# A transformer tower's second attention and output phase in two row bands and visits of four, with weights centred by GpSimd

## The diff under test

In the second attention the values product is cut into two products of 64 rows for the two row bands, whose results go to two banks; the bias products that open the score banks move ahead to the first attention's projections; the queries and keys, the turned scores, the values and the mix get other banks; the first half's transposition, shift and values are issued earlier among the second half's; and the exponential's table is brought right after the first queries. In the third attention the multiplications by cos and sin become one instruction over both. In the output phase the spreading products are issued in groups of four on four row groups, the first expert's product comes ahead of the last two rests' spreads, and the sum of products 4 and 5 moves from VectorE to GpSimd; it is added to the total in halves at the end. The centring of the down weights moves from VectorE to GpSimd, as a halving sum of six adds, a scaling and a subtraction. The diff, cut to its core:

```diff
@@ -222,9 +223,16 @@
+        PAIR_BANKS = (2, 6)
+        QUERY2_BANK, KEY2_BANK = 4, 5
...
-            return PS[:, 4 * g + 2, :].rearrange("q (u k c) -> q u k c", u=2, k=2)[:, :, k]
+            return PS[:, PAIR_BANKS[g]:PAIR_BANKS[g] + 2, 0:HC].rearrange("q s (u k d) -> q u s k d", u=2, k=2)[:, :, :, k]
+        def by_block(t, g):
+            return half(t, g).rearrange("q (u s d) -> q u s d", u=2, s=2)
@@ -246,11 +254,11 @@
-        DOWN_BANKS = (2, 6, 0, 5, 1, 3, 0, 5)
-        REST_SPREAD_BANKS = (0, 5, 1, 3, 1, 3)
+        DOWN_BANKS = (4, 3, 0, 5, 4, 3, 0, 5)
+        REST_SPREAD_BANKS = (0, 5, 2, 6, 1, 3)
...
-        SPREAD_BANKS = (7, 4, 7, 4, 2, 6, 2, 6)
+        SPREAD_BANKS = (7, 1, 7, 1, 2, 6, 1, 6)
@@ -451,42 +460,50 @@
+            def open_scores2(g):
+                for n in range(2):
+                    mm(PS[:, g, 0:HC].rearrange("q (w n) -> q w n", n=N), ident_r[:, :],
+                       bias_parts[:, n].unsqueeze(1).to_broadcast([P, 4, N]), start=(n == 0), stop=(n == 1), skip_group_check=True)
...
-            stay_awake(1, 7)
+            pe.wait_ge(sem("bias_step"), 4)
+            open_scores2(0)
...
+            open_scores2(1)
...
-                mm(PS[:, 4 * g, 0:HC], c("aq"), half(h3, g), start=True, stop=True).then_inc(sem("q2_mm"), 1)
-                mm(PS[:, 4 * g + 1, 0:HC], c("ak"), half(h3, g), start=True, stop=True).then_inc(sem("k2_mm"), 1)
+                mm(PS[:, QUERY2_BANK, 0:HC], c("aq"), half(h3, g), start=True, stop=True).then_inc(sem("q2_mm"), 1)
+                mm(PS[:, KEY2_BANK, 0:HC], c("ak"), half(h3, g), start=True, stop=True).then_inc(sem("k2_mm"), 1)
...
-                    t = tp(PS[:, 4 * g + 1, (u % 2) * P:(u % 2 + 1) * P], s2_shift[:, u * P:(u + 1) * P], ident)
+                    t = tp(PS[:, TURNED2_BANKS[g], (u % 2) * P:(u % 2 + 1) * P], s2_shift[:, u * P:(u + 1) * P], ident)
...
-                for n in range(2):
-                    mm(PS[:, 4 * g, 0:HC].rearrange("q (w n) -> q w n", n=N), ident_r[:, :],
-                       bias_parts[:, n].unsqueeze(1).to_broadcast([P, 4, N]), start=(n == 0), stop=(n == 1), skip_group_check=True)
...
-                        t = mm(PS[r, 4 * g, (w % 4) * N:(w % 4 + 1) * N], q2[r, w * N:(w + 1) * N],
+                        t = mm(PS[r, g, (w % 4) * N:(w % 4 + 1) * N], q2[r, w * N:(w + 1) * N],
...
-                    t = mm(PS[:, 4 * g + 2, (u % 2) * HC:(u % 2 + 1) * HC], h3[:, u * P:(u + 1) * P], values_and_centring,
-                           start=True, stop=True)
+                    for s in range(2):
+                        r = slice(HALF * s, HALF * s + HALF)
+                        t = mm(PS[:, PAIR_BANKS[g] + s, (u % 2) * P:(u % 2 + 1) * P].rearrange("q (k d) -> q k d", k=2), h3[r, u * P:(u + 1) * P],
+                               values_and_centring[r].rearrange("q (k s d) -> q k s d", k=2, s=2)[:, :, s],
+                               start=True, stop=True)
@@ -496,8 +513,8 @@
                             r = slice(HALF * p, HALF * p + HALF)
-                            at = ((u % 2) * 2 + s) * (D + 1)
-                            t = mm(PS[r, 4 * g + 3, at:at + D + 1], p2[r, u, s * HALF:(s + 1) * HALF],
+                            at = HC + (u % 2) * (D + 1)
+                            t = mm(PS[r, PAIR_BANKS[g] + s, at:at + D + 1], p2[r, u, s * HALF:(s + 1) * HALF],
                                    v2[r, 2 * u + s, :], start=True, stop=True)
@@ -508,16 +525,15 @@
             ffn_down("ffn2", 1, 7)
-            pe.wait_ge(sem("bias_step"), 4)
             scores2(0)
             queries_keys2(1)
+            turn2(0)
             pe.wait_ge(sem("v2_centred"), 2)
...
             scores2(1)
-            turn2(0)
             values2(1)
+            mix2(0)
             turn2(1)
-            mix2(0)
             mix2(1)
@@ -689,8 +705,8 @@
-            def spread_routes(e):
-                rows = slice(4 * NE * (e % 4), 4 * NE * (e % 4 + 1))
+            def spread_routes(e, group):
+                rows = slice(4 * NE * group, 4 * NE * (group + 1))
                 mm(PS[:, SPREAD_BANKS[e], :], pick[rows, e, :], route_rows[rows, :], start=True, stop=True)\
@@ -710,40 +726,40 @@
             spread_rests(5, 1)
-            spread_routes(0)
-            spread_routes(1)
             pe.wait_ge(sem("hh_ready"), 2 * CH - 1)
...
             every = slice(0, COLS)
+            expert_down(0, DOWN_BANKS[0], every)
             pe.wait_ge(sem("hh_ready"), 2 * CH)
-            expert_down(0, DOWN_BANKS[0], every)
-            pe.wait_ge(sem("rests_out"), 2)
             spread_rests(2, 0)
             spread_rests(3, 1)
+            spread_routes(0, 2)
+            pe.wait_ge(sem("rests_out"), 1)
+            spread_routes(1, 3)
+            pe.wait_ge(sem("rests_out"), 2)
             expert_down(1, DOWN_BANKS[1], every)
-            pe.wait_ge(sem("routes_out"), 2)
-            spread_routes(2)
-            spread_routes(3)
             pe.wait_ge(sem("rest_weighted"), 1)
             expert_down(2, DOWN_BANKS[2], every)
-            pe.wait_ge(sem("rest_weighted"), 2)
+            pe.wait_ge(sem("routes_out"), 2)
+            pe.wait_ge(sem("rest_weighted"), 4)
+            for e in range(2, 6):
+                spread_routes(e, e - 2)
             expert_down(3, DOWN_BANKS[3], every)
+            pe.wait_ge(sem("expert_weighted"), 1)
+            expert_down(4, DOWN_BANKS[4], every)
             pe.wait_ge(sem("expert_weighted"), 2)
-            spread_routes(4)
-            spread_routes(5)
-            pe.wait_ge(sem("rest_weighted"), 4)
-            expert_down(4, DOWN_BANKS[4], every)
             expert_down(5, DOWN_BANKS[5], every)
             pe.wait_ge(sem("routes_out"), 6)
-            spread_routes(6)
-            spread_routes(7)
+            spread_routes(6, 0)
+            spread_routes(7, 1)
             pe.wait_ge(sem("expert_weighted"), 3)
...
             pe.wait_ge(sem("rests_weighted"), 2)
+            pe.wait_ge(sem("expert_weighted"), 5)
             rests_down(0)
@@ -851,11 +867,13 @@
-                f(half(q2, g), PS[:, 4 * g, 0:HC], ACT.Identity, scale=float(D) ** -0.5, bias=q2_bias[:, :])\
+                f(half(q2, g), PS[:, QUERY2_BANK, 0:HC], ACT.Identity, scale=float(D) ** -0.5, bias=q2_bias[:, :])\
...
+                if g == 0:
+                    bring_table(ACT.Exp)
...
-                f(p2[:, 2 * g:2 * g + 2, :], PS[:, 4 * g + 1, 0:HC].rearrange("q (u n) -> q u n", n=P),
+                f(p2[:, 2 * g:2 * g + 2, :], PS[:, TURNED2_BANKS[g], 0:HC].rearrange("q (u n) -> q u n", n=P),
@@ -1032,6 +1050,18 @@
+            blocks = down_w[:, :].rearrange("q (n d) -> q n d", d=D)
+            pool.wait_ge(sem("down_w_loaded"), 16)
+            pool.wait_ge(sem("k1_dve"), 6)
+            g_.tensor_tensor(down_sums[:, :, :], blocks[:, :, 0:D // 2], blocks[:, :, D // 2:D], ALU.add).then_inc(sem("down_summed"), 1)
+            for n, wide in enumerate((16, 8, 4, 2, 1)):
+                pool.wait_ge(sem("down_summed"), n + 1)
+                g_.tensor_tensor(down_sums[:, :, 0:wide], down_sums[:, :, 0:wide], down_sums[:, :, wide:2 * wide], ALU.add)\
+                    .then_inc(sem("down_summed"), 1)
+            pool.wait_ge(sem("down_summed"), 6)
+            g_.tensor_scalar(down_sums[:, :, 1:2], down_sums[:, :, 0:1], 1.0 / D, None, ALU.mult).then_inc(sem("down_summed"), 1)
+            pool.wait_ge(sem("down_summed"), 7)
+            g_.tensor_tensor(blocks, blocks, down_sums[:, :, 1:2].to_broadcast([P, CH, D]), ALU.subtract).then_inc(sem("down_centred"), 1)
@@ -1096,9 +1126,8 @@
             sum_pair(0, 2)
-            pool.wait_ge(sem("pairs_summed"), 3)
-            pool.wait_ge(sem("experts_summed"), 1)
-            sum_pair(0, 4)
+            pool.wait_ge(sem("expert_weighted"), 6)
+            sum_pair(4, 5)
@@ -1228,11 +1257,6 @@
-                if w == 4:
-                    ve.wait_ge(sem("down_w_loaded"), 16)
-                    block_sums("down", down_w[:, :], DOWN_AT[CH] // D)
-                if w == 5:
-                    less_means("down", down_w[:, :], DOWN_AT[CH] // D).then_inc(sem("down_centred"), 1)
@@ -1267,36 +1291,41 @@
-            keys2(0)
-            ffn2_out(1)
-            keys2(1)
-            for g in range(2):
+            def shift2(g):
...
-                rows = PS[:, 4 * g, 0:HC].rearrange("q (w n) -> q w n", n=N)
+                rows = PS[:, g, 0:HC].rearrange("q (w n) -> q w n", n=N)
...
-            for g in range(2):
+            def values2(g):
...
-                v.tensor_tensor(v2[:, 4 * g:4 * g + 4, 0:D].rearrange("q (u s) d -> q u s d", s=2),
-                                two_products(g, 0).rearrange("q u (s d) -> q u s d", s=2),
+                v.tensor_tensor(v2[:, 4 * g:4 * g + 4, 0:D].rearrange("q (u s) d -> q u s d", s=2), two_products(g, 0),
...
+            keys2(0)
+            ffn2_out(1)
+            shift2(0)
+            keys2(1)
+            values2(0)
+            shift2(1)
```

(63 more changed lines are left out.)

## What the kernel has to compute

```python
h = tok(x, ...)                                        # patch conv, layer norm, ffn, windowed attention, ffn
h = layernorm(h + attn(h, Wq, bq, Wk, bk, Wv, bv, beta))
h = layernorm(h + ffn(h, ...))                         # rotary causal attention, then top-2 of 8 experts
# attn: softmax(Q K^T / sqrt(64) + bias) V, with
bias = sum(beta[n] * cos(2 * pi * abs(i - j) / T) for n, T in enumerate((24.0, 720.0)))
# ffn, its experts:
weights = top2_normalised(softmax(flat @ router_w.T))
for e in range(8):
    hh = silu(flat @ w1[e].T) * (flat @ w3[e].T)       # 170 hidden values
    out = out + weights[:, e:e+1] * (hh @ w2[e].T)
return x + out
```

## Baseline

| what | before |
|---|---|
| time, median of 3 | 118.26 us |
| profiled execution, time and span | 118.35 us and 116.5 us |
| busy share PE, DVE, ACT, POOL | 88%, 71%, 54%, 25% |
| chain of waits by engine | PE 60%, DVE 20%, ACT 6%, DMA 5%, issue 4% |
| second attention's bias products on the chain, first and second half | 0.43 and 0.23 us |
| first and last subtract-and-shift of the second attention on DVE end at | 51.18 and 52.51 us |
| first normed half that leaves the second attention (DVE) starts at | 56.31 us |
| two rotary multiplications by cos and sin (DVE, first half's keys) | 0.76 us |
| GpSimd idle between the masks and the layer norm's variance | 31.82 us |
| one visit of two route spreads on the chain | 0.42 to 0.43 us |
| last down product on the chain ends, the last store's data is ready | 108.03, 114.07 us |

### One profiled run, no edit

How to read it: one execution, slowest core, us unless ns; L and a number is a source line. 1 busy time by engine, 2 the same in 40 slices (tenths; PEclk the granted TensorE clock), 3 DMA queues, 4 the chain that set the end, 5 groups by cost and what they waited for, 6 DMA issues and landing times.

```text
span 116.5 us, 2167 instructions
## 1 busy us (share of the span) xinstructions
PE 102.6 (88%) x818; PEld 66.3 (57%) x822; DVE 82.4 (71%) x175; ACT 63.4 (54%) x123; POOL 29.3 (25%) x60
## 2 busy tenths in 40 slices
PE   5978987999998889999499989799999998999920
PEld 2334545467665645686277767488888874232510
DVE  0001515698999899368778993769589999869991
ACT  5003557775523753277674678377566668455340
POOL 7400025860000000000334074030012341767300
PEclk9999999999999999999999999999999999999995
DMA  3999993000000000000000000000000000000003
GB/s 117 394 393 419 444 402 123 0 0 0 6 0 0 0 3 0 8 0 0 0 0 6 0 0 6 0 0 0 0 0 6 3 0 0 3 0 0 0 0 90
DMA packets 2682, 7.05 MB, mean 61 GB/s; under 512 B 1264, under 2 KB 1392, under 8 KB 2544
## 3 DMA queue, kind: packets, MB, share of 16 engines
q1 hardware_dynamic: 2128, 6.79, 14.8%
q10 hardware_dynamic: 544, 0.13, 0.5%
HBM read 6.66 MB, written 0.26 MB: 59 GB/s over the span
## 4 chain that ended last, share of the span: by engine, by line
PE 60%; DVE 20%; ACT 6%; DMA 5%; issue 4%; POOL 1%; SPq 1%; ACTq 0%
PE PS L672 9%; PE PS L673 9%; PE PS L680 7%; DMA shared_x<-x_dram 5%; DVE top L1184 4%; PE PS L330 4%; PE PS L340 4%; PE PS L540 3%; DVE shifted L1186 2%; PE PS L369 2%; PE PS L305 2%; DVE sq_sums L1124 2%; ACT shared_f L773 2%; PE PS L380 2%; PE PS L488 1%
## 5 line engine op out<-in xcount | busy, mean ns | idle before, releaser
L672 PE MATMUL PS<-xf,up_hi 128*128 128x512 f32 x44 | 17.7, 401 | 0.2 <-DVE xf L1347 0.2
L1399 DVE TENSOR_TENSOR shared_h<-PS,shared_f 128x512 f32<-128x512 f32 x22 | 15.0, 682 | 3.3 <-ACT shared_f L934 2.8
L673 PE MATMUL PS<-xf,up_lo 128*128 128x512 f32 x44 | 17.3, 392 | 0.0
L934 ACT ACTIVATE shared_f<-PS 128x512 f32<-128x512 f32 x22 | 13.1, 596 | 6.1 <-PE PS L673 5.9
L759 ACT ACT_TABLE_LOAD x8 | 10.3, 1283 | 0.9 <-PEq L1616 0.7
L672 PEld LDWEIGHTS PS<-xf,up_hi 128*128 128x128 f32 x44 | 8.3, 188 | 2.0 <-issue 0.4
L1184 DVE TENSOR_REDUCE top<-PS 128x8 f32<-128x512 f32 x12 | 8.2, 686 | 1.6 <-PE PS L369 1.2
L673 PEld LDWEIGHTS PS<-xf,up_lo 128*128 128x128 f32 x44 | 8.3, 188 | 1.6
L1186 DVE TENSOR_TENSOR shifted<-PS,top 128x512 f32<-128x512 f32 x12 | 8.3, 691 | 0.4
L834 ACT ACTIVATE probs<-PS 128x512 f32<-128x512 f32 x8 | 4.8, 597 | 6.6 <-PE PS L380 6.6
L680 PE MATMUL PS<-shared_h,down_w 128*64 128x512 f32 x32 | 8.0, 607 | 0.4 <-issue 0.4
(11 more groups left out here) (206 smaller groups left out, 210.7 us busy)
## 6 DMA issues: line engine op xcount, KB each, us to landing
shared_x<-x_dram SPq DMA_DIRECT2D x3, 576.0 KB, 4.6
shared_x<-x_dram SPq DMA_DIRECT2D x3, 512.0 KB, 8.0
up_w<-pack_d_dram SPq DMA_DIRECT2D x1, 1408.0 KB, 12.2
pack_c_sb<-pack_c_dram SPq DMA_DIRECT2D x1, 860.5 KB, 13.5
pack_b_sb<-pack_b_dram SPq DMA_DIRECT2D x1, 455.0 KB, 9.3
down_w<-pack_e_dram SPq DMA_DIRECT2D x1, 352.0 KB, 13.9
pack_a_sb<-pack_a_dram SPq DMA_DIRECT2D x1, 162.0 KB, 6.4
out_dram<-normed SPq DMA_DIRECT2D x2, 64.0 KB, 1.8
```

What stands on the lines that cost most here:

```text
L672: mm(up, up_hi[:, at:at + P], moving, start=True, stop=False)
L673: mm(up, up_lo[:, at:at + P], moving, start=False, stop=True).then_inc(sem("up_mm"), 1)
L934: f(gate[:, n % UPBUF, :], PS[:, UP_BANKS[n % UPBUF][0], :], ACT.Silu).then_inc(sem("gated"), 1)
L1399: v.tensor_tensor(hh[:, ch, :, g * HC:(g + 1) * HC], PS[:, UP_BANKS[n % UPBUF][1], :].rearrange("q (s c) -> q s c", s=2), gate[:, n % UPBU ...
```

## Forecast, written ahead of the run

The prediction took TensorE and VectorE in turn to hold the core, with hardly a gap between them. Gains of 0.6 + 1.1 + 0.1 + 0.3 (output phase net of tail) = 2.1 us gave 116.1 us, range 114.9 to 117.3.

## Measured

New time over old: 0.9911, so faster.

| what | before | after |
|---|---|---|
| time, median of 7 runs | 118.26 us | 117.24 us |
| ratio after to before, 95% interval | | 0.9911 (0.9886 to 0.9936) |
| profiled execution, time and span | 118.35 and 116.5 us | 116.83 and 115.0 us |
| fourth to eighth maximum of the first attention (starts) | 8.24 us | 7.44 us |
| from there to the second attention's first sum of squares | 18.60 us | 18.25 us |

The kernel is faster by 0.9%, about half of what was forecast. The stretches of the table follow one another and are read from the two traces: they sum to 85.17 us before and 84.13 us after, 1.04 us less, as in the medians (1.02 us). The rest of the 1.5 us between the two profiled executions lies ahead of the fourth maximum and behind the last normed half (0.28 and 0.18 us), where no instruction was changed. Three stretches became shorter, two hardly, and two became longer.

A forecast was written before the change was run, and what follows sets the result against it.

The forecast's parts named there:

- The first attention: Visits of the first attention: centring leaves VectorE (two visits 2.1 us), one visit costs TensorE 1.83 us; gain 0.6 us.
- The second attention: Second attention up to VectorE's first sum of squares: bias products moved ahead, values products banded, first half earlier; gain 1.1 us.
- the division that the prediction had named: Second attention: VectorE's first sum of squares stands behind the second half's division, which follows the second mix; gain limited to 1.1 us.
- The row bands: Second attention: each values product, 0.86 us over 128 rows, goes onto two row bands and should take about 0.53 us.
- The rotary multiplications joined in pairs: Rotary multiplications by cos and sin, joined in pairs: gain 0.1 us.
- The output phase up to the last expert: Output phase: first expert begins some 0.6 us earlier, one spread visit of 0.43 us saved; gain about 1.1 us.
- The tail: End of the output phase: two added half sums on VectorE, each like the 0.43 us half total, cost 0.86 us.

## Looking back

### Why the gain was half of the forecast

The kernel became faster mainly because the centring of the down weights left VectorE: with that part alone the kernel took 0.9917 of the time before, against 0.9911 with the whole change. The other parts won about as much as they lost again: the second attention and the rotary products 0.47 us and the output phase up to its last expert 1.23 us, against 1.22 us in the tail, the sums behind the last expert, and 0.28 us in the experts' up products. The measured 117.24 us lies just inside the forecast range (114.9 to 117.3 us), but two terms of the sum were wrong and one was missing.

- **The first attention, forecast 0.6 us, measured 0.80 us: the mechanism right.** The forecast was that without the centring TensorE would pace the visits to the windows. With the centring on VectorE two visits took 2.12 us each; TensorE's own work is 1.80 us a visit, and visits now follow one another on TensorE without a gap. The maxima that end these two visits stand 1.66 and 1.80 us behind the ones before them, so the gain came out 0.20 us larger than counted. GpSimd's eight centring operations, 28.0 to 32.8 us, didn't hold up VectorE's maxima and subtractions, which read PSUM: they took 0.69 us with and without them.
- **The second attention, forecast 1.1 us, measured 0.35 us: the step that failed.** The prediction let TensorE's shorter work reach the norm through the second mix and the second division, and put the way over ScalarE at nothing. In the changed kernel the path ran there: the second half's scores, their shift, transposition and exponential, then the load of ScalarE's table for the square root (1.28 us) and the first half's squares, with VectorE idle for 0.35 us ahead of its sum of squares. In the kernel before, the two ways had ended only 0.05 us apart (55.28 us over ScalarE, 55.33 us over the division), so time taken off the way over the division alone could give no more than that. The new order puts the first transposition (0.32 us) ahead of the second scores and the first mix (0.61 us) ahead of the second transposition. With only TensorE's old order restored, the way from the first attention's eighth maximum to this sum of squares took 17.81 us instead of 18.25 us (18.60 us before the change), and the limit became the division that the prediction had named. So the order cost 0.44 us of the missing 0.75 us. Most of the rest is, by the rows and without a run of its own, the row bands' part of the next point, 2 x 0.12 us; the last 0.07 us stays open.
  The Trainium skill, "ScalarE: Activation LUTs", section "What ACT_TABLE_LOAD costs", gives about 1283 ns for a load, whatever the set; the trace agrees (1.28 us each).
- **The row bands were sized a little too well.** A half's values product, cut into two bands of 64 rows, was put at 0.53 us and took 0.65 us, against 0.86 us over 128 rows: 0.21 us saved each, not 0.33 us. The Trainium skill, "TensorEngine Tiling (Array Packing)", section "Theoretical Speedup", gives up to twice the speed for a dimension of at most 64; here it was 1.3 times. Four spreads of routing weights on four bands of 32 rows took 0.44 us, as long as two on two bands (0.43 us).
- **The rotary multiplications joined in pairs, forecast 0.1 us, measured 0.12 us: right.**
- **The output phase up to the last expert, with an earlier first expert and one spread visit saved, forecast 1.1 us, measured 1.23 us: right.**
- **The tail, forecast a loss of 0.86 us, measured 1.22 us: mis-sized.** The forecast counted two added half sums on VectorE, and they cost 0.84 us. The rest is a hold-up that wasn't counted: GpSimd's pair sum ends at 106.81 us, and VectorE's sum of products 6 and 7, started at 106.28 us, takes 1.07 us instead of 0.69 us. With the old tail put back, the end came only 0.35 us earlier, since the hold-up grew to 1.53 us.
  The Trainium skill, "SBUF — State Buffer", section "SBUF: two separate sides", says that a GpSimd operation that reads SBUF and a VectorE operation with two SBUF inputs share one pair of ports, which whoever starts first holds for its whole instruction. The traces agree: VectorE's held-up sum ended 0.54 us after GpSimd's with the new tail and with the old one put back, and in the kernel before a sum of products 4 and 5 that met GpSimd's took 0.94 us.
- **The experts' up products, not in the forecast, 0.28 us longer.** No instruction of theirs was changed. The small tile of means, which no longer holds the down weights' means, had shrunk from 11 to 8 columns, and every tile allocated behind it, the products' moving tile among them, had moved by 32 bytes; from the first of the 88 products to the first spread it then took 22.91 us instead of 22.63 us. With that one line put back they took 22.63 us. The granted clock isn't the reason: it stood at 1.00 through this stretch in the trace before and in the trace after.

Term by term, the forecast of 2.1 us was 1.06 us above the 1.04 us of the traces: 0.75 us too much in the second attention, 0.36 us in the tail and 0.28 us in the up products, less 0.20 us and 0.13 us that the first attention and the output phase gave beyond it. With the order, the tail and the tile put back together, the kernel took 116.48 us, 0.9833 of before, and 0.95 us less than the changed kernel by the stretches of its trace. That this comes near to the 1.06 us is in part a coincidence, since it also takes back half sums that the forecast had counted. Why the placement costs what it costs, and which of the moved tiles it hangs on, is not shown; only that it does.

### What to carry to other kernels

When work is taken off an engine, follow the path behind it by the wait that ends last, a table load on ScalarE included, before a freed product is issued earlier: what is moved ahead for one half delays the other half's chain. A sum moved to GpSimd wasn't free here, because VectorE had a sum of two SBUF tiles to do at the same time. Compare the stretches that were not touched too: a changed tile size can move every tile behind it, which cost 0.28 us here.

### What was not expected of the hardware

- A shift by 32 bytes of all tiles behind a small one, the moving tile among them (its weights stayed where they were), went with 22.91 us instead of 22.63 us for 88 products of 128x512 over the whole stretch, 1.2%: 22.91, 22.91 and 22.92 us in the three traces with the new placement, 22.63, 22.63, 22.63 and 22.61 us in the four with the old one.
- VectorE's sum of two SBUF tiles took 0.69 us alone, and 0.94, 1.07 and 1.53 us where it met GpSimd's sums; its maxima over PSUM took 0.69 us beside GpSimd's work.
- In one profiled run TensorE's granted clock stood at 0.51 for 3.3 us in the middle of the kernel, behind a stretch with TensorE busy for 3.42 of 3.70 us at the full clock (1.00); the way from the eighth maximum to the sum of squares took 1.3 us longer in that run. What made the clock fall is not shown.
